# Causal attention with its fills alternating, its projection two units later, and the two turns of a key pair side by side

### What does this kernel compute?

```python
q = jnp.einsum('bse,hde->bhsd', x, Wq) + bq[None, :, None, :]
k = jnp.einsum('bse,hde->bhsd', x, Wk) + bk[None, :, None, :]
v = jnp.einsum('bse,hde->bhsd', x, Wv) + bv[None, :, None, :]
scores = jnp.einsum('bhsd,bhtd->bhst', q, k) / scale
scores = jnp.where(causal[None, None], -jnp.inf, scores)
att = jax.nn.softmax(scores, axis=-1) / scale
z = jnp.einsum('bhst,bhtd->bhsd', att, v).reshape(b, s, h * dh)
x = x + z @ proj
```

### What was edited?

Three things change in the schedule. Ahead of the first score stand five fills instead of twelve, in the order query, key, value, query, key; the other seven go into the first seven units. In every pair, query and key fills now alternate (tile 2a is a query tile, 2a + 1 a key tile), the semaphores count queries and keys instead of even and odd tiles, and a query group's scores wait only for its own query and key tiles. The projection of a pair comes three units after its last block has been weighed, before it was one. Inside a unit the two turns of a key pair stand at the same place, the mix half a step behind them, each score at (j + 0.5)/(q + 1) of its unit instead of (j + 0.25)/(q + 1).

```diff
-    order = [("fill", 0, tile) for tile in range(FILLS)] + [("score", 0, 0)]
-    late = []
-    for n in range(n_units + 6):
+    order = [("fill", 0, tile) for tile in (0, 1, QK_TILES, 2, 3)] + [("score", 0, 0)]
+    first = [4, 5, QK_TILES + 1, 6, 7, QK_TILES + 2, QK_TILES + 3]
+    projections = {}
+    for n in range(n_units + 8):
         b, i = n // 4, n % 4
-        side, late_now = late, []
+        side = projections.pop(n, [])
+        if n < len(first):
+            side.append(("fill", 0, first[n]))
...
                 if q == NC - 1 and s == 1:
-                    late_now.append(("project", p, 0))
-        late = late_now
+                    projections[n + 3] = [("project", p, 0)]
...
-            lists.append([((j + 0.25) / (q + 1), 2, ("score", n + 1, j)) for j in range(q + 1)])
-        lists.append([(m / max(1, len(side)), 0, e) for m, e in enumerate(side)])
+            lists.append([((j + 0.5) / (q + 1), 2, ("score", n + 1, j)) for j in range(q + 1)])
+        groups = []
+        for e in side:
+            if groups and e[0] in ("turn", "mix") and groups[-1][-1][0] == "turn":
+                groups[-1].append(e)
+            else:
+                groups.append([e])
+        lists.append([((m + (0.5 if e[0] == "mix" else 0.0)) / len(groups), 0, e) for m, g in enumerate(groups) for e in g])
...
                     if m == 0:
-                        wait_copied(pe, ("fill", p, FILLS - 1))
+                        wait_copied(pe, ("fill", p, QK_TILES + q))
...
-                        if j == 0 and q == 0 and s == 0 and n % 4 == 0:
-
-                            for sem in stacked:
-                                pe.wait_ge(sem, PAIR_LANDED * (p + 1))
+                        if j == 0 and s == 0 and n % 4 == 0:
+
+                            pe.wait_ge(queries_stacked, 64 * (NC * p + q + 1))
+                            pe.wait_ge(keys_stacked, 128 * (NC * p + q + 1))
...
-                                w = (wq if tile < 4 else wk)[:, P * p:P * (p + 1)]
-                                mm = pe.matmul(bank, w, k.xn(tile % 4), start=True, stop=True)
+                                w = (wq if is_query(tile) else wk)[:, P * p:P * (p + 1)]
+                                mm = pe.matmul(bank, w, k.xn(tile // 2), start=True, stop=True)
```

More of the change, by code:

```diff
@@ L1659, in causal_attention @@
     RING = 5
-    names = ("scored part_max raw_max halved split stacked_even stacked_odd maxed exped bank_filled copied_v copied_s mixed totalled inverted weighed")
+    names = ("scored part_max raw_max halved split queries_stacked keys_stacked maxed exped bank_filled copied_v copied_s mixed totalled inverted weighed")
     tiles = [("q_parts", [P, 2, 2, T], F16), ("k_low", [P, 2, 2, T], F16), ("probs", [P, 2, 4, T], F32), ("probs_t", [P, RING, CH], F32),
@@ L1663, in causal_attention @@
              ("inv", [P, 2, 4], F32), ("shares", [P, 2, CH], F32), ("z", [P, 2, 16, P], F32)]
-    with phase(nc, names, tiles) as (scored, part_max, raw_max, halved, split, stacked_even, stacked_odd, maxed, exped, bank_filled, copied_v, copied_s, mixed, totalled,
+    with phase(nc, names, tiles) as (scored, part_max, raw_max, halved, split, queries_stacked, keys_stacked, maxed, exped, bank_filled, copied_v, copied_s, mixed, totalled,
                                      inverted, weighed,
@@ L1713, in first_query, with is_query @@
             return max(0, kt - 4 * blocks[b][1])
[L1715 to L1721, removed]
+        def is_query(tile):
+            return tile % 2 == 0
         with nc.Block() as block:
@@ L1812, in fill_column @@
             def fill_column(p, tile):
-                n = 8 * (tile // 4) + p
+                n = 8 * (tile % 2) + p
                 return pair_columns[:, n:n + 1]
@@ L1833, in _ @@
                         if n >= 2:
-                            pool.wait_ge(stacked[n % 2], stacked_through(n - 2))
+                            pool.wait_ge(queries_stacked if is_query(tile) else keys_stacked, (64 if is_query(tile) else 128) * (n // 2))
                         high, low = halves[:, n % 2, 0, :], halves[:, n % 2, 1, :]
@@ L1848, in _ @@
                         sp.wait_ge(split, n + 1)
-                        tokens = slice(CH * (tile % 4), CH * (tile % 4 + 1))
+                        tokens = slice(CH * (tile // 2), CH * (tile // 2 + 1))
+                        landed = queries_stacked if is_query(tile) else keys_stacked
                         for s in range(2):
                             high, low = (halves[64 * s:64 * s + 64, n % 2, a, :] for a in range(2))
-                            if tile < 4:
+                            if is_query(tile):
                                 places = [(q_parts[0:64, p % 2, s, tokens], high), (q_parts[64:P, p % 2, s, tokens], low)]
@@ L1857, in _ @@
                             for place, piece in places:
-                                sp.dma_start(place, piece).then_inc(stacked[n % 2], 16)
-                for sem in stacked:
-                    sp.wait_ge(sem, PAIR_LANDED * 8)
+                                sp.dma_start(place, piece).then_inc(landed, 16)
+                sp.wait_ge(queries_stacked, 64 * NC * 8)
+                sp.wait_ge(keys_stacked, 128 * NC * 8)
             @block.scalar
```

### What does the profiler show before the change?

How to read it: one execution, slowest core, us unless ns; L and a number is a source line. 1 busy time by engine, 2 the same in 40 slices (tenths; PEclk the granted TensorE clock), 3 DMA queues, 4 the chain that set the end, 5 groups by cost and what they waited for, 6 DMA issues and landing times. The chain is left out here.

```text
span 3252.1 us, 43690 instructions
## 1 busy us (share of the span) xinstructions
PE 2869.0 (88%) x15334; PEld 1310.0 (40%) x15334; DVE 2033.5 (63%) x3714; ACT 1741.0 (54%) x3498; POOL 340.9 (10%) x311
## 2 busy tenths in 40 slices
PE   6489999999989779878745999999999999969999
PEld 3222323223324444444223554545545455434444
DVE  4499999999918646744551767666676666732222
ACT  5226666666666645654412756566665665722222
POOL 0420000000004203310001100101001010003000
PEclk9779999999999999999976999999999999979999
DMA  0222010000001001000033101101011010042000
GB/s 22 90 39 30 10 22 1 1 1 1 1 22 52 2 27 52 2 8 10 1 94 72 40 11 29 40 1 40 11 30 40 1 40 1 1 129 53 1 1 13
DMA packets 70893, 84.69 MB, mean 26 GB/s; under 512 B 13674, under 2 KB 56084, under 8 KB 70164
## 3 DMA queue, kind: packets, MB, share of 16 engines
q1 hardware_dynamic: 65364, 74.56, 9.9%
q10 hardware_dynamic: 5312, 7.34, 0.7%
HBM read 52.23 MB, written 4.26 MB: 17 GB/s over the span
## 5 line engine op out<-in xcount | busy, mean ns | idle before, releaser
L960 DVE TENSOR_REDUCE tops<-psum 128x1 f32<-128x512 f32 x960 | 606.7, 684 | 61.6 <-PE psum L890 58.1
L936 ACT ACTIVATE probs_t<-psum 128x1024 f32<-128x1024 f32 x512 | 498.1, 1021 | 269.5 <-PE psum L917 269.2
L1876 ACT ACTIVATE probs<-psum,neg_max,unscale_l3a 128x512 f32<-128x512 f32 (+3 forms) x640 | 452.2, 713 | 114.6 <-DVE neg_max L1922 112.8
L1913 DVE TENSOR_REDUCE tops<-psum 128x1 f32<-128x512 f32 (+2 forms) x576 | 351.3, 619 | 164.7 <-PE psum L1767 161.6
L1794 PE MATMUL psum<-mats,probs 128*128 128x128 f32 x2176 | 336.1, 278 | 13.9 <-ACT probs L1876 4.7
L890 PE MATMUL psum<-ks_l1a,qs_l1a 96*128 96x512 bf16 x960 | 334.8, 388 | 3.7 <-DVE tops L960 3.7
L1794 PEld LDWEIGHTS psum<-mats,probs 128*128 128x128 f32 x2176 | 254.2, 141 | 177.9 <-issue 61.4
L1742 PE MATMUL psum<-probs_t,scratch 128*64 128x512 f32 (+3 forms) x1280 | 313.3, 555 | 4.9 <-ACT probs_t L1890 3.9
L917 PE MATMUL psum<-qs_l1a,ks_l1a 99*128 99x512 bf16 x1024 | 305.2, 381 | 0.9 <-ACT probs_t L936 0.4
L906 PE MATMUL psum<-probs_t,scratch 128*32 128x512 f32 x2048 | 272.7, 605 | 0.6 <-ACT probs_t L936 0.6
L1763 PE MATMUL psum<-scratch,q_parts 128*128 128x512 f16 (+3 forms) x640 | 225.8, 353 | 51.0 <-ACT probs L1876 35.7
(11 more groups left out here) (348 smaller groups left out, 4218.3 us busy)
## 6 DMA issues: line engine op xcount, KB each, us to landing
xpos<-in_const_xpos SPq DMA_DIRECT2D x8, 1024.0 KB
q_parts<-halves SPq DMA_DIRECT2D x128, 64.0 KB, 2.0
scratch<-halves SPq DMA_DIRECT2D x128, 64.0 KB, 2.0
k_low<-halves SPq DMA_DIRECT2D x128, 64.0 KB, 2.0
xe_l3f<-combine_dram SPq DMA_DIRECT2D x4, 2048.0 KB
w_l2f<-in_L_ffn_w ACTq DMA_DIRECT2D x2, 2048.0 KB, 12.0
up_l3f<-in_L_ffn_gate_upT SPq DMA_DIRECT2D x1, 4096.0 KB
qs_l1a<-pieces_dram SPq DMA_DIRECT2D x27, 128.0 KB
```

The lines of the kernel that those rows point to most:

```text
L936: act.activation(probs_t[:, n % 4, :], k.psum[:, 2 * CH * (n % 2):2 * CH * (n % 2) + 2 * CH], ACT.Exp, scale=8.0 ** -0.5).then_inc(exped, 1)
L960: dve.tensor_reduce(tops[:, b % 2, m // NC, m % NC:m % NC + 1], ring_bank(e), AX.X, ALU.max)\
L1876: act.activation(probs[:, b % 2, n % 4, CH * j:CH * j + w], k.bank(c % S_BANKS, w), ACT.Exp, scale=unscale[:, h:h + 1], bias=neg_max[:, n ...
L1913: dve.tensor_reduce(tops[:, n % 2, j:j + 1], bank, AX.X, ALU.max).then_inc(part_max, 1)
```

### How long did it take before?

| | us |
|---|---|
| median of 3 runs (3256.57 to 3260.28) | 3259.86 |
| the profiled execution's own time | 3253.9 |
| its span in the profile | 3252.1 |
| TensorE matmul (PE) busy in the span | 2869.0 |
| VectorE (DVE) busy | 2033.5 |
| ScalarE (ACT) busy | 1741.0 |
| GpSimd (POOL) busy | 340.9 |

### What was expected?

The prediction took TensorE to set the pace in the attention stage and counted what leaves its line: front 18 + projection 9 + order 6 = 33 us off 3259.86, so 3227 us, range 3208 to 3245.

### What happened to the run time?

New time over old: 0.9958, so close to no change.

The kernel after the change takes 3246.72 us (median; before, beside it, 3260.29): a ratio of 0.9958, 95% interval 0.9947 to 0.9968. That is 13.6 us off, where 33 were forecast, and outside the range of 3208 to 3245 us.

A forecast was written before the change was run, and what follows sets the result against it.

The forecast's parts named there:

- the front: Stage start: first score some 24 us earlier, not all kept; second query group near 1779 instead of 1796.60, 18 us gained.
- the order inside a unit: Turns and mixes on TensorE: mixes mostly followed by scores instead of turns, at most 19 us, 6 counted.
- The projection two units later: TensorE's wait for z, 10.0 us in eight times, goes in seven of them: 9 us gained.
- the 0.06 us that a turn takes longer behind a mix: TensorE's turns: 0.66 us right behind a mix, 0.60 behind a score; saved on up to 320 pairs, at most 19 us.
- The scores' waits for exponentials: TensorE's scores waiting for exponentials, 35.7 us: left as they are, fewer in some units, more in units with a share.
- The strongest way to a slower kernel: Paired turns leave ScalarE and VectorE too little time; scores' waits more than double, by 45 us: about 3272 us; slower 0.04.

### Why was the prediction wrong?

The direction was right, the size was not: 33 us were forecast and 13.6 measured. **The main cause of the gain is the front**, the first score starting as soon as one tile of queries and one of keys are laid out: with the front and the alternating fills alone, projection and order inside the units as before, the kernel took 3243.07 us against 3258.24 (ratio 0.9956), as much as the whole change brings (0.9958). **The main cause of the miss is the order inside a unit**, forecast to gain 6 us and measured to cost 5.5.

The traces measure the stage from the attention's first fill to its last weigh: 1113.8 us before, 1098.9 after, 14.9 less. That is 18.1 less than the forecast sum; 2.1 of it lie in the front, 4.5 in the projection, 11.5 in the order. Of TensorE's time in the six middle head pairs (1 to 6), what is left without its waits is called its own time. A turn transposes exponentials, a mix multiplies two turns' worth of them with the values, and a run of mixes is mixes that follow each other directly on TensorE.

- **The front, forecast at 18 us: right in its mechanism, 15.9 measured.** The first score was forecast some 24 us earlier, as fewer transfers stand ahead of it; counted from the first fill it came 13.85 us behind instead of 38.32, 24.5 earlier. That not all of it would stay, since seven fills now stand among the first units, held as well: with the front alone the stage lost 15.9 us. One part of it was not in the forecast, the granted clock: behind its wait for the transfers TensorE ran 8.12 busy us at the lower level before and 4.20 after, by estimate about 2 of the 17.9 us by which the first block then ended earlier. With the front alone the clock was low for 3.4 us more and the first block 16.3 us earlier, so there the clock gave less.
- **The projection two units later, forecast at 9 us because TensorE's waits for the weighed block (z) go: the mechanism right, the size double.** The waits for z did go, seven of eight. But added to the front the later projection shortened the stage by 4.5 us, not 9: in pairs 1 to 6 the 7.5 us of waits for z left, while shares and projections waited 4.3 us more for VectorE's copies out of the side banks. The step that failed was to count a wait as removed without asking what TensorE would meet a few instructions later.
- **The order inside a unit, forecast at 6 us gained: wrong in sign.** Added to front and projection it cost 5.5 us of the stage, which went from 1093.4 to 1098.9 us. The step that failed was the term itself, the 0.06 us that a turn takes longer behind a mix, "on up to 320 pairs". Counted in pairs 1 to 6, only 78 runs of mixes were followed by a turn before, and 54 after: 24 times 0.06 us is 1.4 us. What was not counted is the reverse: 18 of the 48 blocks there, whose last two mixes ran unbroken, now have a score between them, and the runs of mixes rose from 222 to 240. TensorE's own time rose with them, from 769.8 us with front and projection to 773.3. With the score taken out from between the last two mixes of all 48 blocks it was 764.4 us, 0.19 us for each run fewer; at that price the 18 breaks are 3.4 of these 3.5 us. The waits rose by 3.0 us in all besides; 4.0 us of turns waiting for ScalarE to copy a fill out of a side bank are new, while others shrank. The forecast had named the side banks, but let the gain outweigh them.
- **It needed both halves.** Paired turns alone cost 1.6 us of the stage; later scores alone gained 1.5, some 3 if a short fall of the clock in that trace is taken out; together they cost 5.5.
- **The scores' waits for exponentials, forecast as unchanged: right** (35.7 us before, 33.7 after). The strongest way to a slower kernel, that they would more than double, did not come.

The three steps, 15.9 + 4.5 - 5.5 = 14.9 us, are differences of one trace each, so they add up by construction; the time agrees with their sum, 13.6 us (10.4 to 17.3 by the interval). Two things are open. With the score taken out from between the last mixes, the waits in pairs 1 to 6 rose by 6.4 us and the stage was only 0.9 us shorter; the runs show that the waits grow, not which link of the chain of score, maximum, exponential and freed bank sets it. And why the two halves of the order cost so much more together than apart is shown in part only: the breaks of the mixes are priced, the waits are not.

### What carries over to other kernels?

A transfer-bound front can be shortened by starting on the first tile of each kind: count the time to the first useful instruction, and take off the work that moves behind it. In a steady loop, TensorE's line and the chains through the other engines were close to each other here: 8.6 us taken off TensorE's own time by pairing the turns came back as 10.8 us of waits, so a removed wait or switch is worth its time only if nothing behind it is nearly late. When events are sorted into a new order, write out TensorE's sequence at the edges of a block too: here what was counted inside the units was 1.4 us in six head pairs, and 3.5 of the 6.5 us lost in these pairs lay where a block ends.

### What did the runs show of the hardware that was not expected?

A run of mixes costs extra to enter and leave: a block's last two mixes, two scores and seven turns took 2.90 us where a score stood between the mixes, and 2.65 us where the mixes were together; joining them in 48 blocks of six head pairs took 9.0 us off TensorE's own time (its time there without its waits), 0.19 us for each run fewer. By the rows' own sizes a mix works on a 128*64 tile and its neighbours on 128*128 ones.

The Trainium skill, "TensorEngine Tiling (Array Packing)", section "Key Properties", says that a change of the tiling mode drains TensorE. The trace agrees in that the extra time comes where these sizes change; no run here tells a drain from another cause. The number type is not all of it: mix and turn are both float32, and four turns took 0.66 us behind a mix and 0.60 behind a float16 score.

The granted clock fell once in the steady part of one execution: in the run with later scores it was 0.50 for 3.4 us of one head pair, behind waits of 1.06, 0.15 and 0.64 us, and that pair took 1.6 us longer than two others with the same order of work. Two pairs earlier the same three waits stand at the same place, and the clock stayed at 1.00.
